# Planning each load from the issue of the one before it, in a two-layer attention and expert kernel

### Which function is being tuned?

```python
# layer A: attention in windows of 128 rows, each window sees itself and the one before
sim = einsum('bwid,bwjd->bwij', q, k2) * scale        # v2 = k2
out = einsum('bwij,bwjd->bwid', softmax(mask(sim)), v2)
x = layernorm(x + einsum('bnd,de->bne', out, w_out) + b_out)
# layer B: causal attention, 16 heads of 16, rotary positions, over 2048 rows
q, k = rope(x) @ Wq.T + bq, rope(x) @ Wk.T + bk       # v = x @ Wv.T + bv
ctx = softmax(causal(q k^T * scale)) @ v
x1 = layer_norm(x + ctx @ out_proj_w.T + out_proj_b)
gates = softmax(x1 @ gate_w.T + gate_b)               # 8 experts, the best 2 are used
y = layer_norm(x1 + sum over best 2 of gate * (x1 @ expert_w[e].T + expert_b[e]))
x = layernorm(x + y)
```

### Which lines change?

In `plan()`, a pair of SyncE steps of one name that is not tied by an explicit dependency is noted in `in_turn`. For such a pair the later step may be planned from the time at which SyncE has issued the earlier one (`clock[engine]`), instead of its landing plus the settling time. Explicit dependencies are planned as before, and no instruction and no semaphore wait is written differently: only the order that `plan()` returns can change, and with it which PSUM bank a step is given. Among SyncE's first steps the loads of x (`load_x` of tiles 0 to 3, ranks -7 to -6.81) then stand between those of the query and key weights (-6.99), the first bias (-6.865), and the output and input weights (-6.74 and -6.615).

```diff
     rows = {step: list(row) for step, row in (*stage_steps().items(), *job_steps().items())}
-    previous = {}
+    previous, in_turn = {}, set()
     for step in sorted(rows, key=lambda x: (x[0], x[1:])):
         if step[0] in previous:
+            if rows[step][0] == "SP" and previous[step[0]] not in rows[step][3]:
+
+                in_turn.add((previous[step[0]], step))
             rows[step][3] = rows[step][3] + [previous[step[0]]]
         previous[step[0]] = step
...
         for x in next_of[step]:
-            ready[x] = max(ready[x], done + SETTLE[engine] + 90 * (rows[x][0] == engine and engine in ("DVE", "POOL")))
+            landed = done + SETTLE[engine] + 90 * (rows[x][0] == engine and engine in ("DVE", "POOL"))
+            ready[x] = max(ready[x], clock[engine] if (step, x) in in_turn else landed)
             left[x] -= 1
```

### What does the profiler show before the change?

The page is one execution under the profiler, slowest core; times in us unless marked ns, Lnnn a source line. Parts: engine busy times, 40 slices in busy tenths (PEclk is TensorE's granted clock), DMA queues, the critical chain, the costliest instruction groups (busy, mean ns, idle before and its releaser), DMA issues.

```text
span 1440.2 us, 28031 instructions
## 1 busy us (share of the span) xinstructions
PE 1388.6 (96%) x9600; PEld 778.4 (54%) x9600; DVE 1088.4 (76%) x2736; ACT 784.5 (54%) x1707; POOL 427.2 (30%) x707
## 2 busy tenths in 40 slices
PE   8899999999999999999999999999999999999995
PEld 6767655554455545354656655555444355555542
DVE  3765877887797887778645897878778787888745
ACT  3235365555665555665654445554656567655651
POOL 4434522322232131112433543333121110111233
PEclk9999999999999999999999999999999999999997
DMA  3865422231211121121115232222120011111100
GB/s 116 196 175 130 126 57 61 57 80 27 64 47 47 40 59 46 28 57 27 48 54 148 80 90 68 57 58 64 31 60 21 23 26 26 34 32 43 25 23 12
DMA packets 161511, 88.56 MB, mean 61 GB/s; under 512 B 114166, under 2 KB 157998, under 8 KB 161115
## 3 DMA queue, kind: packets, MB, share of 16 engines
q1 hardware_dynamic: 161371, 86.78, 23.1%
HBM read 60.71 MB, written 25.43 MB: 60 GB/s over the span
## 4 chain that ended last, share of the span: by engine, by line
PE 47%; DVE 5%; issue 2%; ACT 2%; POOL 1%; DMA 1%; SPq 1%; POOLq 0%; DVEq 0%; ACTq 0%
PE bank L1533 11%; PE bank L1420 10%; PE bank L1397 8%; PE bank L1369 8%; DVE mxs L1061 2%; PE bank L1490 1%; ACT pbuf L974 1%; PE bank L1509 1%; PE bank L1373 1%; PE bank L1402 1%; PE bank L1519 1%; PE bank L1468 1%; PE bank L1451 1%; PE bank L1476 1%; PE bank L1426 0%
## 5 line engine op out<-in xcount | busy, mean ns | idle before, releaser
L1061 DVE TENSOR_REDUCE mxs<-bank 128x1 f32<-128x512 f32 (+3 forms) x1120 | 708.8, 667 | 145.7 <-PE bank L1369 75.3
L974 ACT ACTIVATE pbuf<-bank 128x512 f32<-128x512 f32 (+1 forms) x1112 | 589.0, 599 | 313.9 <-PE bank L1397 138.6
L1369 PE MATMUL bank<-ks,qs 96*128 96x512 bf16 (+3 forms) x1280 | 423.2, 349 | 5.8 <-DVE mxs L1061 3.5
L1397 PE MATMUL bank<-qs,ks 99*128 99x256 bf16 (+3 forms) x1536 | 421.8, 319 | 5.4 <-DVE mxs L1061 2.1
L1420 PE MATMUL bank<-pbuf,vcur 128*17 128x256 f32 (+3 forms) x3072 | 253.5, 469 | 0.3
L1397 PEld LDWEIGHTS bank<-qs,ks 99*128 99x128 bf16 x1536 | 142.6, 98 | 161.0 <-issue 41.1
L1533 PE MATMUL bank<-ew,x1T 128*128 128x512 f32 x464 | 222.4, 601 | 0.4 <-DVE mxs L1061 0.3
L1369 PEld LDWEIGHTS bank<-ks,qs 96*128 96x128 bf16 x1280 | 123.6, 99 | 128.9 <-issue 40.9
L1420 PEld LDWEIGHTS bank<-pbuf,vcur 128*17 128x17 f32 x3072 | 79.9, 97 | 147.4 <-issue 109.6
L1533 PEld LDWEIGHTS bank<-ew,x1T 128*128 128x128 f32 x464 | 82.0, 190 | 72.4 <-issue 60.8
L954 ACT ACTIVATE etmp<-bank,small 128x256 f32<-128x256 f32 x116 | 48.7, 471 | 80.2 <-PE bank L1533 80.2
(11 more groups left out here) (279 smaller groups left out, 1753.1 us busy)
## 6 DMA issues: line engine op xcount, KB each, us to landing
vcur<-v_scratch SPq DMA_DIRECT2D x92, 136.0 KB, 2.4
parts_scratch<-parts SPq DMA_DIRECT2D x29, 384.0 KB, 3.3
xw<-windows SPq DMA_DIRECT2D x29, 256.0 KB, 2.8
qs<-parts_scratch SPq DMA_DIRECT2D x32, 192.0 KB, 3.7
ks<-parts_scratch SPq DMA_DIRECT2D x28, 192.0 KB, 3.6
qs<-parts_scratch SPq DMA_DIRECT2D x32, 128.0 KB, 3.1
v_scratch<-vst SPq DMA_DIRECT2D x29, 136.0 KB, 2.3
x_scratch<-x SPq DMA_DIRECT2D x29, 128.0 KB, 1.7
```

The lines of the kernel that those rows point to most:

```text
L974: nc.scalar.activation(pbuf[:, u0:u0 + heads, nj * P - cols:nj * P], bk[:, 0:heads * cols].rearrange("p (h t) -> p h t", h=heads), ACT.Exp)\
L1061: v.reduce_max(mxs[:, j * HJ + h:j * HJ + h + heads, c], bk[:, 0:heads * cols].rearrange("p (h t) -> p h t", h=heads), AX_X)\
L1369: last = mm(bk[:, x * cols:(x + 1) * cols].rearrange("p (n t) -> p n t", t=P), qs6[0:KR, pos % QRING, head // HJ, j, head % HJ, :], ks5[0: ...
L1397: last = mm(bk[:, x * cols:(x + 1) * cols].rearrange("p (n t) -> p n t", t=P), ks5[0:KR + NPART, kslot, kb % GT, head, :], qs6[0:KR + NPAR ...
```

### What were the times without the change?

| | |
|---|---|
| median of 3 runs | 1440.35 us (1437.79 to 1442.79) |
| the profiled execution: its own time, its span | 1441.97 us, 1440.2 us |
| TensorE (PE) busy | 1388.6 us, 96% of the span |
| VectorE (DVE), ScalarE (ACT), GpSimd (POOL) busy | 1088.4, 784.5, 427.2 us |
| PE busy in 150 to 300 us, 300 to 600 us | 146.30, 297.01 us |
| PE busy in 1300 to 1400 us, 1400 to 1440 us | 96.99, 24.53 us |
| mean granted clock of TensorE | 0.99 |
| DMA | 88.56 MB, 61 GB/s over the span |

### What was expected?

TensorE was taken to bound the kernel nearly everywhere, busy for 1388.6 of 1440.2 us. The sum was 1440.35 - 1.3 (start) - 2.7 (new order), or about 1436 us, with a range of 1425 to 1447 us.

### Faster or slower?

Run time stayed within half a per cent, down by 0.32%.

The kernel after the change takes 1437.01 us (median of 20 runs, 1433.79 to 1439.15), the kernel before 1441.35 us (20 runs, 1437.79 to 1445.06). The ratio is 0.9968, 95% interval [0.9961, 0.9976], which is 4.6 us less, with an interval from 3.5 to 5.6 us. The profiled execution after took 1437.83 us, with a span of 1436.0 us.

The account below looks back on a forecast made before the run.

Parts of the forecast that it names:

- I count 1 to 1.5 us gained here: At the start, x of tile 1 lands some 3 us earlier and fills TensorE's holes between 10 and 15 us.
- the steady part should change little: After the start, loads of one kind are mostly tied to a store or freed buffer, so little changes there.
- The hole at 45 us and the low clock at 90 us: A 2.57 us hole at 45 to 50 us and 1.75 us lost to the clock at 90 to 95 us may vanish.
- The 2.7 us of gain that the sum put on the new order: Behind the start, the planner orders everything anew: 2 to 3 us of gain on average, quite uncertain.
- the 1.3 us of the start: The sum's term for the earlier input of the first tiles, counted as 1 to 1.5 us gained.
- Waits for x of later tiles: TensorE's waits for later tiles' input, 4.7 us in all; these loads still follow the last read of their buffer.
- The other side: New matmul order makes TensorE wait for maxima or parts, with low clock: 6 to 8 us, about 1447 us; slower: 0.18.

### Why the prediction came out near, and which of its steps were wrong

The prediction said 1436 us, within 1425 to 1447 us, and the kernel took 1437.01 us: 4.6 us less than before by the ratio, 0.9968 [0.9961, 0.9976]. The sum was near; its parts were not, so part of that is luck.

**What made the gain.** The changed plan orders SyncE's queue and, with it, all engines' work, and TensorE, which sets the time, waits less in two stretches. The first is from 95 to 450 us, where the work of tiles 7 to 17 is laid between the score products; TensorE's own order differs only up to about 225 us. TensorE is idle there for 6.1 us before (3.47 + 2.58) and 3.1 us after (1.16 + 1.89). With the rule for tile and job numbers below 16 alone, the kernel took 1438.01 us beside 1441.7 us, 4.0 us less (interval 2.5 to 5.6 us), and this idle time was 2.9 us. The second is from 690 to 880 us, with 4.3 us idle before and 2.3 us after. With the rule for 16 and above alone the kernel took 1440.06 us beside 1441.7 us, 1.7 us less (0.4 to 3.0 us). The two add up to 5.7 us, more than the 4.6 us of the full change, but within the intervals. So the larger part comes from the change of the early order, and the stretch around 770 us is the smaller. The granted clock does not make the gain: its mean is 0.991 over the 20 executions of the full change, and 0.991 over 31 and over 21 of the kernel before. With the rule for 16 and above alone, where it was 0.9920 beside 0.9913, about 1 us of the 1.7 us may be the clock's (an estimate).

The profiled executions alone do not show the 4.6 us piece by piece. Between their spans, 1440.2 and 1436.0 us, lie 2.0 us of idle time of TensorE (51.6 and 49.6 us) and 2.2 us of its busy time (1388.6 and 1386.4 us), which is shorter with less half clock. In the first 95 us the idle time even rose, from 14.3 to 16.7 us, but in the three other kernels whose early order is that of before it was 13.9 to 16.4 us there, so this is mostly scatter of single executions. By about 450 us, at the last product with the values of the fifteenth job, the full change is not ahead at all (449.63 us, before 449.22 us), and with the rule below 16 alone this point came at 448.02 us. Four kernels with the order of before reached it from 448.49 to 451.08 us, so single profiles do not settle the 4.0 us of the early part; it rests on the times of 7 and 31 executions.

**The step that was not borne out: "I count 1 to 1.5 us gained here".** This was for x of the first tiles asked for earlier. The mechanism up to 20 us is as foretold: tile 1 is transposed at 9.42 instead of 14.39 us and TensorE is busy for 5.00 instead of 3.40 us between 10 and 15 us. But with the loads of x alone the kernel took 1441.18 us beside 1441.7 us, ratio 0.9998 [0.9989, 1.0007], that is from 1.6 us less to 1.0 us more. No gain is shown, and one of 1 us is not excluded. In its profile the waits only changed hands by 95 us: the 2.0 us for x were gone, but 2.2 us for GpSimd's rotary step were new, and those for VectorE's maxima were 4.0 instead of 1.8 us. Filled holes at the start are a gain only where what comes next is not held by something else. I had priced the holes from TensorE's rows and had not followed the other engines.

The full change has more of this. Its first tile is later (its projections ended at 33.5 instead of 30.1 us), its first score products began at 60.2 instead of 55.3 us and came in a block, and TensorE stood for 3.69 us until the maxima's parts were ready at 67.4 us. The loads of x do not do this by themselves: with them alone the projections ended at 33.4 us too, but the score products began at 55.3 us, and with the rule for numbers below 16 without the loads of x they began at 56.0 us; only both together had 59.2 to 60.2 us. In the two profiles with this early order, half clock was granted three times in the first 96 us, for 13.6 us in sum; in the six others once or twice, for 6.8 to 10.2 us.

**The step that failed: "the steady part should change little".** The reason given was that loads of one kind are mostly tied to a store or a freed buffer. Without the loads of x, the rule for numbers below 16 still brought 3.0 us (1.7 to 4.3 us), and TensorE's idle time from 95 to 450 us fell to 3.5 us (1.75 + 1.76). So enough of the pairs were bound by the modelled landing to move the order. Which of the v, key and query transfers does this, and through which of the many waits of under 1 us, wasn't taken apart and stays open. The trace of before had shown that this stretch held 6 us of idle time; I had read its windows as full.

**The hole at 45 us and the low clock at 90 us "may vanish or come again elsewhere".** They came again: TensorE is busy for 3.30 of 5 us at 45 us, and the clock is 0.50 from 90 to 95 us. The 2.7 us of gain that the sum put on the new order had no place in it, and was too small: nearly all of the 4.6 us came from there. That the sum came near is luck, as the 1.3 us of the start stood in for the rest.

**Waits for x of later tiles.** The prediction left the 4.7 us of these waits in place. They fell to 0.3 us. The largest, 2.2 us for x of tile 25, went because the planner, told that a key load need not wait for the landing of the one before it, gathers twelve of them in a train, puts the load of x ahead of it and has TensorE free that load's buffer earlier (the product that frees it ran at 752.28 instead of 754.79 us). Moving the load of x is not enough: with that one load moved ahead by hand and all else left, the kernel took 1442.99 us beside 1441.7 us, ratio 1.001 [1.0001, 1.0019]. The moved load stood in SyncE's queue for 3.2 us until its buffer was free, and TensorE then waited 2.84 us for the last of the twelve key loads, still issued between other loads at 772.91 us. With the rule for these key loads alone (train, load of x and TensorE's order all moved), it took 1437.51 us beside 1442.01 us, 3.7 us less (2.3 to 5.0 us). How much of that is the train's and how much that of TensorE's new order is not shown.

**The other side.** New waits for VectorE's maxima did come (TensorE's waits for the parts of the maxima rose from 2.4 to 4.9 us), as the strongest way to a slower kernel had it, but the kernel was faster all the same.

### What carries over to other kernels?

A model that makes one DMA wait for the landing of another of its kind, which the queue does not do, spreads a train of small loads over the queue; others stand between them, and the last load of the train comes late. When a load is found late, look at the loads just behind it before you move it: the engine may only change what it waits for. Look also at when its buffer is free: a load that waits at the head of the queue holds all behind it. And where an order is planned by a program, judge a change of its model by idle time in each stretch of the binding engine, and by kernels that have one part of the new order each; the hole that the change is seen to fill first need not show in the time.

### What did the runs show of the hardware?

The end of the kernel differs between executions though TensorE's and ScalarE's work and order there are the same. (In the full change and in the kernel with the rule for 16 and above, two of VectorE's steps and a few of GpSimd's and SyncE's have changed places.) TensorE goes idle for 2.71 us between 1401 and 1411 us, and half clock is granted, for 3.4, 6.8 or 10.2 us, from 0.6 us before to 2.5 us after the end of that idle time. Read from the traces of eight kernels:

| half clock after 1400 us while TensorE works | from the last product with the values of the last job but one to the end of the span |
|---|---|
| 3.4 us | 79.9, 79.9 us |
| 6.8 us | 80.8, 80.9, 80.9, 81.0 us |
| 10.2 us | 82.3, 82.8 us |

The full change's profile has 3.4 us there, and that of before 10.2 us, so 2.4 us of the 4.2 us between the two profiled spans lie in the tail. The two with 3.4 us are the full change and the rule for 16 and above. Those with 10.2 us are the kernel before and the one with the load moved by hand. Three kernels with the late order of before and the one with the key loads alone had 6.8 us. Whether the full change makes the shorter stretches likelier was not settled; its mean granted clock over 20 executions, 0.991, is no higher than that of before. The Trainium skill, "TensorE: Matmul & The Clock Gate", section "Part 1: The HAM clock gate (the "warmup" mystery)", says of the monitor's timing that "it doesn't reset when your kernel starts", so that the same kernel meets it at another place each time; the trace agrees, as the low stretches begin at 1403.7 to 1411.7 us, at no fixed distance from the same idle time.

A shorter wait, too, is followed by half clock in one execution and not in another. In the kernel before, TensorE's 2.2 us of waiting for x at 770.6 us are followed by half clock for 3.4 us. The three other kernels with this wait, of 2.1 to 2.2 us (the rule below 16 with and without the loads of x, and the loads of x alone) had the full clock in all of 768 to 780 us.

The first third scatters as well: the four kernels whose order up to 450 us is that of before reached the same step (the last product with the values of the fifteenth job) at 448.49, 449.22, 450.95 and 451.08 us. So a difference of 2.6 us between two single profiles of such kernels, a third of the way through, can be scatter alone.
